# Moving the output scaling between the two score passes of an even step

## What was changed

The scaling becomes a function. In an even step inside a layer it is called between the score pass of head 0 and that of head 1. After the last step of a layer (`s == own`) it stands at the head of the step, and the call at `own + 1` keeps the old place. Its waits, operands and shape are the same.

```diff
+            def scale_output(s, n):
+                if s < G + 1:
+                    return
+                k = (n - 2) // G - 1
+                dve.wait_ge(pv_done, k + 1)
+                dve.wait_ge(r_copied, k + 1)
+                if k >= 2:
+                    dve.wait_ge(projected, G * (k - 1))
+                dve.sem_inc(dve_passed, 1)
+                dve.tensor_tensor(OT[:, k % 2, :, :].rearrange("p a q -> p (a q)"), PV[:, 0:G * 128],
+                                  Rsb[:, k % 2, :, :].rearrange("p a q -> p (a q)"), ALU.mult).then_inc(ot_ready, 1)
+
             def step(g, s, n, own, fills):
                 if s < own:
                     for h in range(2):
...
                                                  nmax[:, n % 2, h:h + 1]).then_inc(capped[h], 1)
+                        if h == 0 and s % G == 0:
+                            scale_output(s, n)
+                elif s == own:
+                    scale_output(s, n)
...
-                if 2 <= s <= own + 1 and (s - 1) % G == 0:
-                    k = (n - 1) // G - 1
-                    dve.wait_ge(pv_done, k + 1)
-                    dve.wait_ge(r_copied, k + 1)
-                    if k >= 2:
-                        dve.wait_ge(projected, G * (k - 1))
-                    dve.sem_inc(dve_passed, 1)
-                    dve.tensor_tensor(OT[:, k % 2, :, :].rearrange("p a q -> p (a q)"), PV[:, 0:G * 128],
-                                      Rsb[:, k % 2, :, :].rearrange("p a q -> p (a q)"), ALU.mult).then_inc(ot_ready, 1)
+                if s == own + 1:
+                    scale_output(s + 1, n + 1)
```

## The program it belongs to

```python
def step(t, p):                                  # one of the 12 layers
    tn = _ln(t, norm_g, norm_b)
    t = _mha(tn, tn, skv, sq, sow, sob, tgt_mask) + t      # 16 heads of 64, 512 tokens
    tn = _ln(t, norm_g, norm_b)
    t = _mha(src, tn, ckv, cq, cow, cob, src_mask) + t     # 32 context tokens
    tn = _ln(t, pg, pb)
    t = t + (jax.nn.relu(tn @ w1 + b1) @ w2 + b2)
    return (t, None)

# in _mha
scores = jnp.einsum('bhqd,bhkd->bhqk', q, k) * D ** (-0.5)
scores = jnp.where(mask[:, None] == 0, jnp.float32(-1000000000.0), scores)
attn = jax.nn.softmax(scores, axis=-1)
o = jnp.einsum('bhqk,bhkd->bhqd', attn, v)
```

## Baseline

| | before |
|---|---|
| time, median (us) | 1967.16 |
| profiled execution, time (us) | 1965.13 |
| its span, slowest core (us) | 1963.3 |
| spans of the eight cores (us) | 1960.1 to 1963.3 |
| PE (TensorE matmul) busy | 1805.5 us, 92% |
| DVE (VectorE) busy | 1350.2 us, 69% |
| ACT (ScalarE) busy | 1281.1 us, 65% |
| POOL (GpSimd) busy | 302.6 us, 15% |
| granted TensorE clock, mean of a core | 0.980 to 0.982 |

### One profiled run, no edit

The page is one execution under the profiler, slowest core; times in us unless marked ns, Lnnn a source line. Parts: engine busy times, 40 slices in busy tenths (PEclk is TensorE's granted clock), DMA queues, the critical chain, the costliest instruction groups (busy, mean ns, idle before and its releaser), DMA issues. The chain is left out here.

```text
span 1963.2 us, 43961 instructions; the slowest of 8 cores (1960.1 to 1963.3 us)
## 1 busy us (share of the span) xinstructions
PE 1805.5 (92%) x14957; PEld 1492.4 (76%) x14957; DVE 1350.2 (69%) x3548; ACT 1281.1 (65%) x3112; POOL 302.6 (15%) x666
## 2 busy tenths in 40 slices
PE   6999999999999999999976999999999999999996
PEld 4787788688778778868864887788688788778865
DVE  3687687577668768757744677677577677767754
ACT  2776676677667667667733776677577677667753
POOL 1012012111201201210111012011102201201110
PEclk9999999999999999999986999999999999999997
DMA  5200020020030002000030200120030020012000
GB/s 137 87 2 2 16 87 2 16 87 2 2 102 2 1 16 87 1 16 2 2 94 15 87 2 2 40 63 2 16 88 1 14 89 2 2 37 66 2 16 2
DMA packets 17704, 64.02 MB, mean 33 GB/s; under 512 B 4048, under 2 KB 6992, under 8 KB 13648
## 3 DMA queue, kind: packets, MB, share of 16 engines
q1 hardware_dynamic: 17488, 61.22, 10.6%
HBM read 61.15 MB, written 0.07 MB: 31 GB/s over the span
## 5 line engine op out<-in xcount | busy, mean ns | idle before, releaser
L916 ACT ACTIVATE Ms<-Ms,nmax 128x512 f32<-128x512 f32 x720 | 514.3, 715 | 284.2 <-DVE nmax L753 281.6
L753 DVE CUSTOM_DVE_ANT_0 Ms<-SC,cap 128x512 f32<-128x512 f32 x720 | 466.8, 686 | 95.8 <-PE SC L1119 93.4
L1132 PE MATMUL TR<-ident,Ms 128*128 128x128 f32 x2880 | 375.8, 273 | 2.8 <-ACT PT L929 1.1
L1132 PEld LDWEIGHTS TR<-ident,Ms 128*128 128x128 f32 x2880 | 329.5, 141 | 46.1 <-issue 30.6
L1155 PE MATMUL PV<-PT,V 128*64 128x128 f32 x5760 | 354.2, 276 | 0.0
L1118 PE MATMUL SC<-Kl,Z 128*128 128x512 f32 x720 | 323.2, 449 | 19.1 <-DVE Kl L693 19.1
L1155 PEld LDWEIGHTS PV<-PT,V 128*64 128x64 f32 x5760 | 310.7, 137 | 30.2 <-issue 30.2
L783 DVE COPY PT<-TR 128x512 f32<-128x512 f32 x360 | 247.6, 688 | 54.6 <-PE TR L1132 49.5
L1119 PE MATMUL SC<-Kh,Z 128*128 128x512 f32 x720 | 283.0, 393 | 0.0
L514 POOL COPY rx<-rinv 128x256 f32<-128x256 f32 x180 | 71.6, 398 | 990.9 <-DVE rinv L764 989.8
L929 ACT ACTIVATE PT<-TR 128x512 f32<-128x512 f32 x360 | 211.3, 587 | 10.9 <-PE TR L1132 7.1
(11 more groups left out here) (167 smaller groups left out, 2569.9 us busy)
## 6 DMA issues: line engine op xcount, KB each, us to landing
wk_sb<-wk SPq DMA_DIRECT2D x12, 1024.0 KB, 7.0
cqo_sb<-cqo SPq DMA_DIRECT2D x12, 1024.0 KB, 12.8
wv_sb<-wv SPq DMA_DIRECT2D x12, 512.0 KB, 9.2
ckv_sb<-ckv SPq DMA_DIRECT2D x12, 512.0 KB, 10.9
wq_sb<-wq SPq DMA_DIRECT2D x12, 512.0 KB, 13.1
wo_sb<-wo SPq DMA_DIRECT2D x12, 512.0 KB, 14.0
ffw_sb<-ffw SPq DMA_DIRECT2D x12, 512.0 KB, 3.4
rows_sb<-rows SPq DMA_DIRECT2D x12, 192.0 KB, 3.3
```

The source lines that it names most:

```text
L753: dve.tensor_tensor_reduce(Ms[:, n % 2, h, :], SC[h][:, :], cap[:, s // NP, :], -SCALE, 3.0e38, ALU.add, ALU.min, nmax[:, n % 2, h:h + 1]) ...
L916: act.activation(Ms[:, n % 2, h, :], Ms[:, n % 2, h, :], ACT.Exp, scale=-1.0, bias=nmax[:, n % 2, h:h + 1], accum_out=rsum[:, n // G % 2, ...
L1132: mm = pe.transpose(TR[h][:, c * 128:c * 128 + 128], Ms[:, m % 2, h, c * 128:c * 128 + 128], ident[:, :])
```

## A guess before measuring

TensorE, busy 92% of the span, bounds the kernel. Late tiles add 10.6 us and late copies about 2 us, less a smaller gain from earlier first passes: 1979 us predicted, 1967 to 1991 us 8 times in 10.

## On the chip

Change in run time: +1.6%.

The change made the kernel slower: the ratio of its time to the time before is 1.0157, with a 95% interval of 1.0106 to 1.0207. The median of its eleven runs is 2012.12 us, and 1967.64 us for ten runs of the kernel before, but in several runs on either side some cores had a lower granted clock, and the ratio leaves out those in which that cost most. The two profiled executions agree in clock (0.979 to 0.980 after) and compare best: 1994.47 us with a span of 1992.7 us, against 1965.13 and 1963.3 us. That is 29.4 us more.

A forecast was written before the change was run, and what follows sets the result against it.

The forecast's parts named there:

- The old place cost VectorE only about 0.04 us, and the new one delays the rest of the even step by about 0.32 us: VectorE, even steps: scaling lay almost wholly in the wait for scores; moved, everything from the second pass comes 0.32 us later.
- The normalised tile reaches TensorE later in three steps of eleven layers, 10.6 us: Tile ahead of cross attention, queued in the even step, TensorE already waiting: three per layer, 33 x 0.32 = 10.6 us.
- VectorE catches up in the wait of the next odd step: Odd step after the delayed even step: VectorE's wait of 0.41 us lets it catch up.
- The late copies cost a little more, estimated at 2 us: Busiest even steps of each tile: later copies to PT free the transpose banks later, estimated 2 us in all.
- Only VectorE's own results come later: Even steps: the sum counted the late normalised tile and copies to PT, with no term for late ScalarE work.
- The projection does not notice: TensorE's projection in the even step: comes behind the transposes, so the later scaling costs it nothing.
- The other side, where a late copy of the reciprocals had held back the first score pass and that led into TensorE's waits: Where ScalarE copies Rsb late, the old order delayed the first pass; if often enough, time falls to 1962 us.
- 180 scalings move: VectorE: the change removes no work and moves 180 scalings of 0.42 us each.

## Looking back

### Why the prediction was right in direction and too small

The new kernel is 1.57% slower (interval 1.06% to 2.07%); spans at equal clock are 1992.7 against 1963.3 us. The main cause is the place of one VectorE instruction. A 0.42 us scaling that used to run while VectorE waited for TensorE's scores now runs while a second set of scores lies ready, and what stands behind it in VectorE's order comes about 0.33 us later, until VectorE next has a wait that takes it up. The kernel before, with nothing moved and a spare addition of the same shape at the new place, had spans of 1996.2 to 2000.5 us on the cores at a clock of 0.979 and 0.980; the new kernel with the old place back in eight of the fourteen even steps of a layer that the change touched took 0.9986 of the time before (0.9952 to 1.0020), with a span of 1966.4 us.

- *The old place cost VectorE only about 0.04 us, and the new one delays the rest of the even step by about 0.32 us.* Right. In a matched step the second score pass moved from 1.54 to 1.87 us after the step's first score product and the normalised tile from 3.25 to 3.57 us, while the first score pass came 0.01 us sooner. The Trainium skill, PSUM — Partial Sum Buffer, section Engine vs sequencer instructions, says that "ScalarE/VectorE/GpSimdE queues are strict FIFO". This trace agrees: the last input of that tile was done about 3 us before VectorE came to it, and it moved by the same 0.32 us as what stood ahead of it.
- *The normalised tile reaches TensorE later in three steps of eleven layers, 10.6 us.* Right, in size too: those steps are 10.7 us longer, and with the old place back in just these three, 9.8 us of that were gone. But there is a fourth such tile, at the end of step 25 in ten of the layers, which the sum left out. It is the last wait of its step, TensorE's transpose of it moved from 4.52 to 4.86 us, and the step costs 3.7 us.
- *VectorE catches up in the wait of the next odd step.* Right for the steps behind those three, which did not change. It failed behind steps 16 and 24: in steps 17 and 25 VectorE has no wait for scores, its copy to PT came 0.34 us later, and both steps became 0.34 us longer.
- *The late copies cost a little more, estimated at 2 us.* This is the term that failed most. VectorE's copy to PT in step 17 (3.8 us), a split of the queries (3.5 us) and ScalarE's copy PX, of the cross attention's weights, in step 27 (2.5 us) cost 9.8 us, and steps 7 and 11 another 1.5 us: 11.3 us instead of 2, and 15.0 us with the overlooked tile of step 25. The estimate came from no row. The trace of before already showed it: in step 17 the eight transposes took 1.31 us instead of 1.04, as the second four stood waiting for VectorE's copy. So a delay of that copy had no slack to be lost in.
- *Only VectorE's own results come later.* This was assumed, as ScalarE was left out of the sum. It failed too. The second exponential needs the second score pass; in step 20 of one layer it began 2.59 us after the first score product instead of 2.38, in step 18 2.63 instead of 2.42. ScalarE's copies stand behind it. In step 27 TensorE's one new wait is for such a copy, and the step costs 2.5 us. In step 25 the copy to PT also comes 0.24 us late, but the later wait for VectorE's tile covers that in all layers but the one without the tile.
- *The projection does not notice.* Wrong in one step. In step 22 no fill stands between the scores and the transposes, nor a later wait that would cover it, and TensorE waited for the output: 0.24 us each, 2.6 us in all. It is a small miss here, yet the margin is thin: with the scaling one place further back, behind both passes, the output is awaited 147 times and the span is 2017.8 us.
- *The other side, where a late copy of the reciprocals had held back the first score pass and that led into TensorE's waits.* The first half was there: in steps 4, 6 and 30 the first pass now begins 0.21, 0.16 and 0.30 us sooner, on average over eleven layers. The second was not: none of these steps became more than 0.01 us shorter. VectorE's wait ahead of the scaling fell by 109 us, and its wait ahead of the score passes rose by 152 us.
- *180 scalings move.* Only 156 did; the 24 at the ends of the layers kept their place. The forecast was not worked out from this number.

The forecast was some 12 us more, and 29.4 us were measured. Of these 10.7 us were foreseen. Of the rest, 17.6 us come from seven further steps of the layer (7, 11, 17, 18, 22, 25, 27) and 1.0 us from the first step of a layer, nearly all of it in one layer, where TensorE's granted clock was 0.50 instead of 1.00 for 1.2 us.

Not settled: what a late second exponential costs by itself. The trace puts the 2.5 us of step 27 down to it, as ScalarE's copy is the only new wait there, but no run delayed ScalarE alone. Nor does any run show why the clock fell in that one place.

### What to carry to other kernels

In an engine's fixed order, the price of an instruction is that of the stretch in which it stands: free in a wait that would last anyway, and its full length less the overlap once work lies ready behind it. Before moving one, list what stands behind it in every kind of step, on the next engine too, and read for each how long it lies ready before it is used; a consumer that is already waiting pays the whole delay. Compare lengths of steps rather than sums of waits: here the waits for normalised tiles rose by 4 us in all, while three steps with such a tile became 10.7 us longer and a fourth 3.7 us, because the same delay was split over two waits. And within a step, go by the wait that ends last: in step 25 the new wait is for ScalarE, but its length is set by VectorE.

### What the runs showed of the hardware

The spare addition reads and writes SBUF alone and took 421 ns; the scaling, a multiplication with one operand in PSUM, took 421 to 423 ns. Between these two instructions of the 128x256 float32 shape on VectorE the place of the operand made no difference.

The Trainium skill, VectorE: DVE Perf Modes, section The TRN2 errata, gives (N+151)/0.96 ns for a float32 `tensor_tensor` add, which is an estimate of 424 ns for 256 elements. The 421 ns of the addition agree with it within 1%, and the scaling's time comes out the same.

Neighbouring instructions of VectorE overlap in the records: the second pass begins 0.34 us after the start of a 0.42 us scaling. So an instruction put in costs about 0.33 us of the order, not its recorded 0.42.
